# A fused attention and mixture-of-experts block: straight code for all batches, q and k transposed on TensorE, the output projection in four pieces, y transposed through the small bank

**Profiler page.** One profiled execution on the slowest core, in us unless ns is written; L12 is line 12 of the kernel. 1 busy time (PEld: TensorE's weight loads), 2 busy tenths in 40 slices (PEclk: granted clock), 3 DMA queues, 4 the chain that ended last, 5 costly groups with the idle time before them and its releaser, 6 DMA issues. The chain is left out here.

```text
span 1298.6 us, 27518 instructions
## 1 busy us (share of the span) xinstructions
PE 989.4 (76%) x9638; PEld 686.0 (53%) x9638; DVE 920.0 (71%) x2029; ACT 767.2 (59%) x1140; POOL 1026.3 (79%) x774
## 2 busy tenths in 40 slices
PE   2456676888887887878868787868888788878867
PEld 2235454556655565555645565555655566545544
DVE  4756666688768876678766877488776877687646
ACT  1357766666657665576656666476565766575611
POOL 2588999899889998799787999789988998984200
PEclk9998988889988998989889899899998899989989
DMA  4023331222232221322122322222213222222000
GB/s 181 16 58 69 56 56 36 55 50 43 49 66 49 42 50 27 74 42 50 41 43 50 50 50 46 61 51 42 50 27 65 42 50 50 59 49 42 1 17 8
DMA packets 154821, 63.75 MB, mean 49 GB/s; under 512 B 137280, under 2 KB 149568, under 8 KB 154560
## 3 DMA queue, kind: packets, MB, share of 16 engines
q1 hardware_dynamic: 154688, 61.98, 24.1%
HBM read 9.52 MB, written 2.10 MB: 9 GB/s over the span
## 5 line engine op out<-in xcount | busy, mean ns | idle before, releaser
L1073 DVE TENSOR_TENSOR pl<-pr,ph 128x2048 f16<-128x2048 f32 x128 | 341.4, 2667 | 11.4 <-POOL ph L460 11.4
L460 POOL TENSOR_SCALAR ph<-pr 128x2048 f16<-128x2048 f32 x128 | 245.3, 1916 | 102.6 <-ACT pr L511 102.5
L511 ACT ACTIVATE pr<-pr 128x1024 f32<-128x1024 f32 x256 | 262.8, 1056 | 0.0
L502 ACT ACTIVATE pr<-S 128x1024 f32<-128x1024 f32 x256 | 260.9, 1022 | 2.5 <-DVE pl L1073 2.0
L677 PE MATMUL O<-Vh,ph 128*128 128x65 f16 x2048 | 220.9, 202 | 8.5 <-DVE O_sb L1086 8.3
L660 PE MATMUL S<-QK 128*128 128x512 f16 x512 | 211.1, 412 | 12.0 <-issue 10.2
L678 PE MATMUL O<-Vl,ph 128*128 128x64 f16 x2048 | 219.8, 200 | 0.0
L679 PE MATMUL O<-Vh,pl 128*128 128x65 f16 x2048 | 219.5, 201 | 0.0
L661 PE MATMUL S<-QK,KS 128*128 128x512 f16 x512 | 207.6, 405 | 0.0
L677 PEld LDWEIGHTS O<-Vh,ph 128*128 128x128 f16 x2048 | 199.1, 103 | 13.5 <-DVE pl L1073 6.9
L678 PEld LDWEIGHTS O<-Vl,ph 128*128 128x128 f16 x2048 | 199.2, 103 | 4.6 <-issue 1.6
(11 more groups left out here) (201 smaller groups left out, 2029.5 us busy)
## 6 DMA issues: line engine op xcount, KB each, us to landing
KS<-QK SPq DMA_DIRECT2D x64, 256.0 KB, 3.6
x_in<-in_x SPq DMA_DIRECT2D x8, 256.0 KB, 3.1
QK<-qks SPq DMA_TRANSPOSE x128, 3.1
x<-in_x SPq DMA_DIRECT2D x8, 256.0 KB, 3.3
out<-hb SPq DMA_DIRECT2D x8, 256.0 KB, 2.7
pr<-in_wqkv SPq DMA_DIRECT2D x1, 1536.0 KB, 7.1
OT<-in_wg SPq DMA_DIRECT2D x1, 576.0 KB, 10.9
OT<-in_wu SPq DMA_DIRECT2D x1, 576.0 KB, 11.8
```

Of the source, the lines that this page charges most:

```text
L460: nc.gpsimd.tensor_scalar(ph[:, h % 2].rearrange("p a q -> p (a q)"), pr[:, h % 2].rearrange("p a q -> p (a q)"), 1.0, 0.0, ALU.mult, ALU. ...
L502: nc.scalar.activation(pr[:, k, 2 * u:2 * u + 2, :], S[u][:], ACT.Tanh, scale=QSCALE * QSCALE / SOFTCLAMP).then_inc(tanh_d, 1)
L511: nc.scalar.activation(half, half, ACT.Exp, scale=SOFTCLAMP * DH ** -0.5).then_inc(exp_d, 1)
L1073: V.tensor_tensor(pl[:, h % 2], pr[:, h % 2], ph[:, h % 2], ALU.subtract).then_inc(plo_rdy, 1)
```

**Starting point.**

| | before |
|---|---|
| median of three runs | 1301.73 us |
| profiled execution, own time | 1300.37 us |
| its span | 1298.6 us |
| granted clock, mean | 0.919 |
| TensorE busy | 989.4 us, 76% |
| VectorE busy | 920.0 us, 71% |
| ScalarE busy | 767.2 us, 59% |
| GpSimd busy | 1026.3 us, 79% |

**Task.**

```python
h = layernorm(x) * (1 + ca) + sa                 # x: (8, 512, 128)
t = rmsnorm(h, norm_w)
q, k, v = split_heads(t @ Wq), split_heads(t @ Wk), split_heads(t @ Wv)   # 16 heads of 64
q = head_rmsnorm(q, q_gamma); k = head_rmsnorm(k, k_gamma)
sim = tanh(q @ k.T / 50) * 50 * 64 ** -0.5
attn = softmax(sim)
x = x + ga * (merge_heads(attn @ v) @ Wo)
h = layernorm(x) * (1 + cb) + sb
x = x + gb * (routed_experts(h) + shared_expert(h))
```

**Patch.** All batches become straight code, so every wait is against a constant. The transposing DMA goes. TensorE transposes the eight 128x128 pieces of qks into M6 (seen as half precision, T16) near the start of each slot, ScalarE copies them to QK in one activation ahead of the exponential, and the projection of q and k waits for that copy. QK changes its layout. The output projection runs in four pieces of two head pairs, in slots 0, 1, 1 and 2. VectorE reads the feed-forward result from ACC earlier in slot 0, the y transposes go to M7 at the end of slot 0, and the addition that makes the output reads M7. In batch -1 the q and k projections go to M7 instead of M6.

```diff
--- before.py
+++ after.py
@@ -60,7 +60,7 @@
 ROUTE_SCALE = 2.5
 GATE_MIN = 0.25
 FFN0 = 7
-VEC_STEPS = 142
+VEC_STEPS = 86
 MAGIC = 1597463007.0
 
 
@@ -121,7 +121,7 @@
         qk = sb("qk", [P, 2, NT, 2, GW])
         sq = sb("sq", [P, 2 * GW])
         qks = sb("qks", [P, 2, 2 * GH, 2, DH], F16)
-        QK = sb("QK", [P, 2, 2, GH, SEQ], F16)
+        QK = sb("QK", [P, 2, RING, SEQ], F16)
         KS = sb("KS", [P, RING, SEQ], F16)
         Vh = sb("Vh", [P, NT, HEADS, DH + 1], F16)
         Vl = sb("Vl", [P, NT, HEADS, DH], F16)
@@ -168,6 +168,7 @@
         ACC = ps("ACC", [P, SEQ])
         M6 = ps("M6", [P, SEQ])
         M7 = ps("M7", [P, SEQ])
+        T16 = M6[:, :].bitcast(F16).rearrange("p (h t) -> p h t", t=P)
         C16 = ACC[:, :].bitcast(F16)
 
         def quiet(at, *shape):
@@ -185,7 +186,7 @@
 
         def proj_banks(b):
 
-            return (M6, ACC) if isinstance(b, int) and b < 0 else (M6, M6)
+            return (M7, ACC) if isinstance(b, int) and b < 0 else (M6, M6)
 
 
 
@@ -311,6 +312,7 @@
         xT_ps = sem("xT_ps")
         ms_ps = sem("ms_ps")
         qk_ps, v_ps = sem("qk_ps"), sem("v_ps")
+        t_ps = sem("t_ps")
         s_ps = sem("s_ps")
         o_ps = sem("o_ps")
         ot_ps = sem("ot_ps")
@@ -326,7 +328,7 @@
         qk_ev = sem("qk_ev")
         hV_rdy = sem("hV_rdy")
         v_ev = sem("v_ev")
-        t_dma = [sem(f"t_dma{i}") for i in range(2)]
+        t_ev = sem("t_ev")
         tanh_d = sem("tanh_d")
         exp_d = sem("exp_d")
         ot_rdy = sem("ot_rdy")
@@ -376,17 +378,7 @@
 
         def run(eng, slot, last_features=None, segment=None):
 
-            for b in (-1, 0, 1):
-                for h in range(HEADS):
-                    slot(b, h)
-            if segment:
-                segment(2)
-            with eng.Fori(2, NB - 2) as b:
-                for h in range(HEADS):
-                    slot(b, h)
-            if segment:
-                segment(NB - 2)
-            for b in (NB - 2, NB - 1):
+            for b in range(-1, NB):
                 for h in range(HEADS):
                     slot(b, h)
             for h in range(FFN0):
@@ -414,19 +406,9 @@
 
                         g = (h + 2) % HEADS // GH
                         hs = slice(GH * (g % 2), GH * (g % 2) + GH)
-                        for i in range(2):
-                            hold(sp, t_dma[i], 16 * (PAIRS * b + (h + 6) // 2))
-                        sp.dma_start(KS[DH:P, hs, :], QK[0:DH, g % 2, 1]).then_inc(k_swap[g], 16)
-                        sp.dma_start(KS[0:DH, hs, :], QK[DH:P, g % 2, 1]).then_inc(k_swap[g], 16)
-                    if live(b, h, 6):
-
-                        g, t, s = (h + 6) % HEADS // GH, (h + 6) % NT, HEADS * b + h
-                        hold(sp, qlo_rdy, s + 7)
-                        if t == 0 and live(b, h, -2):
-                            hold(sp, s_ps, 2 * (s + 2))
-                        sp.dma_start_transpose(QK[:, g % 2, :, :, t * P:(t + 1) * P].rearrange("p r h t -> p (r h) t"),
-                                               qks[:, (h + 6) % 2].rearrange("p n a d -> p (n a d)")
-                                               ).then_inc(t_dma[(h + 6) % 2], 16)
+                        sp.wait_ge(t_ev, HEADS * b + h + 6)
+                        sp.dma_start(KS[DH:P, hs, :], QK[0:DH, 1, hs, :]).then_inc(k_swap[g], 16)
+                        sp.dma_start(KS[0:DH, hs, :], QK[DH:P, 1, hs, :]).then_inc(k_swap[g], 16)
                 sp.sem_inc(stored, 16)
                 run(sp, slot)
                 sp.wait_ge(stored, 16 * (NB + 1))
@@ -480,7 +462,7 @@
                                                 .to_broadcast((P, 2 * GH, DH)), ALU.mult).then_inc(qn_d, 1)
                         hold(pool, qn_d, a + 1)
                         if live(b, h, 5):
-                            hold(pool, t_dma[(h + 7) % 2], 16 * (PAIRS * b + (h + 7) // 2))
+                            hold(pool, t_ps, s + 5 + 1)
                         nc.gpsimd.tensor_scalar(qks[:, (h + 7) % 2, :, 0, :],
                                                 qk[:, par, t].rearrange("p r (h d) -> p (r h) d", d=DH),
                                                 1.0, 0.0, ALU.mult, ALU.add).then_inc(qhi_d, 1)
@@ -514,6 +496,12 @@
                     i, s, c = h % GH, HEADS * b + h, b - 1
                     tile = h - FFN0
                     gate(b, tile, 0)
+                    if live(b, h, 5):
+
+                        g, t = (h + 5) % HEADS // GH, (h + 5) % NT
+                        act.wait_ge(t_ps, s + 5 + 1)
+                        nc.scalar.activation(QK[:, :, GH * (g % 2):GH * (g % 2) + GH, t * P:(t + 1) * P],
+                                             T16.rearrange("p (r h) t -> p r h t", r=2), ACT.Copy).then_inc(t_ev, 1)
                     exponential(b, h, 1)
                     if h == 1 and batch(b + 1):
 
@@ -657,8 +645,8 @@
                     r = k % RING
                     for a in range(2):
                         ks = slice((2 * u + a) * P, (2 * u + a + 1) * P)
-                        mm(S[u][:, a, :], QK[:, r // GH, 1, r % GH, ks], QK[:, r // GH, 0, r % GH, :], start=True, stop=False)
-                        last = mm(S[u][:, a, :], KS[:, r, ks], QK[:, r // GH, 0, r % GH, :], start=False, stop=True)
+                        mm(S[u][:, a, :], QK[:, 1, r, ks], QK[:, 0, r, :], start=True, stop=False)
+                        last = mm(S[u][:, a, :], KS[:, r, ks], QK[:, 0, r, :], start=False, stop=True)
                     last.then_inc(s_ps, 1)
 
                 def values(b, h):
@@ -685,11 +673,25 @@
                     ffn = batch(c) and 0 <= tile < NJ
                     if ffn and h % 2:
                         gate_up(b, tile, 0)
+                    if live(b, h, 5):
+
+                        pe.wait_ge(qlo_rdy, s + 5 + 1)
+                        if live(b, h, 7) and not first(b, 0):
+                            pe.wait_ge(v_evac, s + 8)
+                        elif live(b, h, 4):
+                            pe.wait_ge(t_ev, s + 5)
+                        for n in range(2 * GH):
+                            last = nc.tensor.transpose(T16[:, n, :],
+                                                       qks[:, (h + 5) % 2, n].rearrange("p a d -> p (a d)"),
+                                                       ident16[:])
+                        last.then_inc(t_ps, 1)
                     if ffn and h % 2 == 0:
                         gate_up(b, tile, 0)
                     if h == 2 and batch(b + 1):
 
                         pe.wait_ge(xh_rdy, NT * (b + 2))
+                        if isinstance(b, int) and b == 0:
+                            pe.wait_ge(sqa_d, 12)
                         if live(b, h, -3):
                             pe.wait_ge(ot_rdy, PAIRS * b)
                         transpose4(M7, lambda t: xh[:, t, :]).then_inc(xT_ps, 1)
@@ -699,10 +701,6 @@
                         down(b, tile - 1)
                     if h == 0 and batch(b - 2) and not (isinstance(b, int) and b > NB):
                         down(b - 1, NJ - 1)
-                    if h == 1 and batch(b - 2):
-
-                        pe.wait_ge(yT_rdy, b - 1)
-                        transpose4(ACC, lambda t: aT[:, t * P:(t + 1) * P]).then_inc(y_ps, 1)
                     if h == FFN0 + 1 and batch(c):
 
                         pe.wait_ge(cs_rdy, b)
@@ -711,7 +709,9 @@
                                                        cs[:, t].rearrange("p a e -> p (a e)"), ident16[:])
                         last.then_inc(ct_ps, 1)
                     if h == 2 and batch(c):
-                        output_projection(b, 4, PAIRS)
+                        output_projection(b, 6, PAIRS)
+                    if h == 1 and batch(c):
+                        output_projection(b, 2, 4)
                     if live(b, h, 12):
 
                         g = (h + 12) % HEADS // GH
@@ -721,10 +721,10 @@
                         if first(b, 0):
                             if live(b, h, 11):
                                 pe.wait_ge(sqa_d, s + 12)
+                        elif live(b, h, 5):
+                            pe.wait_ge(t_ev, s + 5 + 1)
                         elif live(b, h, 7):
                             pe.wait_ge(v_evac, s + 8)
-                        if isinstance(b, int) and s == 0:
-                            pe.wait_ge(sqa_d, s + 12)
                         elif live(b, h, 11):
                             pe.wait_ge(qk_ev, s + 12)
                         if isinstance(b, int) and s + 12 in range(0, HEADS, GH):
@@ -747,8 +747,8 @@
                             pe.wait_ge(qk_ev, s + 13)
                             if isinstance(b, int) and s + 12 < SQUARES_ACT:
                                 pe.wait_ge(sqa_d, s + 13)
-                        elif live(b, h, 7):
-                            pe.wait_ge(v_evac, s + 8)
+                        elif live(b, h, 5):
+                            pe.wait_ge(t_ev, s + 6)
```

(22 more changed lines are left out.)

**Effect.** The kernel now needs 2.2% less time.

The changed kernel takes 1274.52 us (median of four, 1273.69 to 1276.33) against 1302.11 us before: a ratio of 0.978, 95% interval 0.9765 to 0.9795, or 28 us less. The time lies in the range that was given, but the gain is twice the 14 us that were forecast.

The account below looks back on a forecast made before the run. Between seams GpSimd was taken to bound the kernel, at seams the chain through TensorE, ScalarE and VectorE. The sum was 1302 - 18 (straight code) + 24 (transposes) - 20 (new seam) = 1288 us, range 1262 to 1322 us.

Parts of the forecast that it names:

- forecast at +24 us: Batch seams: TensorE transposes and ScalarE eviction not fully hidden, 1.3 us for each of two or three heads, over eight seams.
- all 102.6 us of its waits for the exponential: GpSimd at the seams, heads 0 to 4: waits for ScalarE's exponentials, 102.6 us in all.
- Straight code, forecast at 18 us: Batches 2 to 5: removing the loop saves 4.5 us in each of four batches, 18 us, on the path.
- Removing the transposing DMAs, forecast to give nothing: DMA transposes: nobody's long wait, so their removal gives nothing by itself.
- The new seam, forecast at -20 us: Seams: early y transpose ends TensorE's 20.5 us wait for aT, smaller projection pieces fill its waits; together 20 us back.
- The feared slow case, 1338 us: Shared projection bank and eviction ahead of the exponential delay GpSimd 0.4 us in each of 128 heads, plus seams: 50 us more.

**Why the prediction had the direction and missed the size.**

**The main cause of the gain** is the new seam between two batches (the output projection in four pieces of two head pairs, the feed-forward result aT read early, y transposed through the bank M7), on top of straight code. Without any transposes on TensorE these two took the kernel from 1297.4 to 1267.8 us: 12 us from straight code alone and 17.6 us from the seam. **The main cause of the miss** is that at this seam the transposes of q and k on TensorE, forecast at +24 us, cost next to nothing: with them the ratio to the kernel before is 0.978, without them 0.9763, which is 2 us, with an interval of 5 us either way.

The four pieces are what keeps the transposes cheap. With only the pieces put back to two of four head pairs, the changed kernel took 1296.1 us where the kernel before took 1298.3 us on the same chip (0.9981), a loss of 26 us. That isn't a share of the 28 us: with only the loop put back it lost 23 us (0.9956), and 26 and 23 us are more than the whole gain. Stacked one on the other, the parts measure, with the time of a batch from store to store in the profiled executions:

| kernel | ratio to the kernel before | step, in us of 1302 | batches 2 to 5, us each | batch 6, us |
|---|---|---|---|---|
| before | 1 | | 150.5 | 146.0 |
| straight code alone | 0.9895 | -14 | 147.2 | 146.5 |
| and q, k transposed on TensorE | 1.0064 | +22 | 150.2 | 149.7 |
| and aT read early, y through M7 | 0.9981 | -11 | 148.6 | 146.3 |
| and four pieces: the change | 0.978 | -26 | 143.0 | 142.8 |
| straight code and new seam, q and k transposed by the DMA | 0.9763 | | 143.6 | 142.3 |
| the change with the loop put back | 0.9956 | | 148.2 | 144.2 |

The steps are differences of ratios times 1302; an interval of a step is 5 to 6 us either way. The ratios differ from the quotients of the medians given here by up to 0.0014, or 2 us. The steps hold in this order only: the parts are not additive.

**Where GpSimd waits.** The forecast put all 102.6 us of its waits for the exponential at the seams between batches. Of them 43.9 us lie behind 1122.6 us, in the last batch, and 12.9 us ahead of 224.7 us. In the changed kernel the last batch still has 43.5 us; what fell most is batches 2 to 5, from 30.7 to 11.7 us.

**Straight code, forecast at 18 us.** The size was near for the whole change and wrong for the part. Alone it gave 12 us (1285.4 against 1297.4 us); on top of everything else it gives 23 us (putting the loop back: 0.9956 against 0.978). The 18 us took the one straight batch, 146.0 us, for what a looped batch would become. Straight, batches 2 to 5 took 147.2 us each, which is 13 us in place of 18. The reason given, gaps in GpSimd's stream behind register waits, holds in part: the gaps of 0.3 us, 64 of them, vanished, but with straight code on GpSimd alone the kernel gained only 4 us (1293.2 us), while GpSimd's wait for the exponential grew from 102.5 to 115.3 us. Which of the other engines carries the rest was not shown.

**Removing the transposing DMAs, forecast to give nothing.** No run removes them without adding the transposes on TensorE, so nothing shows it by itself. All DMA traffic fell from 63.75 to 30.16 MB, and the kernel before had no long wait for these DMAs.

**Transposes on TensorE and ScalarE, forecast at +24 us, some 3 us a seam.** With the old seam they cost 22 us on top of straight code (1307.5 against 1285.4 us), 3.0 us in each of batches 2 to 5. The agreement is in part luck, since the parts were other ones. The forecast had 1.3 us in each of two or three heads. From 377 to 807 us, three seams, GpSimd's wait for exponentials was 20.5 us with straight code alone and 42.0 us with the transposes, 7 us more a seam, while its waits ahead of the squares (7.8 us) vanished. With the new seam the exponential waits were 8.7 us, and batches 2 to 5 took 143.0 us each with the transposes and 143.6 us without. What the transposes still cost there, 7 us by the profiled spans (1271.9 and 1264.5 us), lies before batch 2.

**The new seam, forecast at -20 us.** Alone, on straight code, it gave 17.6 us (1267.8 against 1285.4 us), close to that. Beside the transposes it gave 37 us (1.0064 to 0.978).

**The step that failed** is the +24 in the sum 1302 - 18 + 24 - 20. It charged the transposes in full at seams that the other part of the change had already cleared. Taken in the order straight code, new seam, transposes, the terms measure -14, -17 and +2 us, where the forecast had -18, -20 and +24. In the old seam TensorE does four head pairs in a block of 3.7 to 4.3 us, the transposes of q and k queue behind it, ScalarE's eviction waits for them (2.99 us), the exponential stands behind that eviction, and GpSimd waits 5.25 us. With pieces of 1.9 us between other work, the transposes do not queue behind a long block and GpSimd waits 1.28 us. The rows before had the parts of this: the seam's waits were read, but the order of TensorE's stream through the seam was not followed.

A second thing was left out of the sum: TensorE's clock at the seam. With the old seam and the transposes it was at 0.50 of full from 675 to 684 us, in and behind idle times of 2.7 and 2.5 us; it was low with straight code alone too (0.50 from 664 to 673 us). In the changed kernel it is 1.00 at that seam. It had come back ahead of the transposes in the old seam, so it slowed the work ahead of the block and the block's first microsecond, and not the transposes themselves. Over the whole span the difference is small: 0.950 in the changed kernel, 0.942 with the transposes and the old seam, 0.941 with only the pieces put back. What part of the 26 us is the clock and what part the order was not separated.

**The feared slow case, 1338 us,** was that the projection bank taken in turn and the eviction ahead of the exponential delay GpSimd by 0.4 us in every slot. The kernel with the transposes and the old seam, 1307.5 us, shows such a delay at the seams; in the middle of a batch of the changed kernel GpSimd takes its instructions back to back.

**What to carry to other kernels.**

Added work and a rearrangement at the same place in an in-order pipeline must not be summed as separate terms: follow each engine's stream through that place with both, since the rearrangement can be worth more with the added work (37 us here) than without it (18 us), and the added work less with the rearrangement (2 us) than without it (22 us). A long block of matrix products that nobody waits for soon, ahead of a short one that others do wait for, is worth cutting into pieces that go between other work: that was 26 us here, and the clock at the seam stayed at 1.00. A saving on the busiest engine's own stream is worth only what is left when its next wait is reached: with straight code on GpSimd alone its idle time ahead of the write of qks fell by 16 us, and the kernel gained 4 us.

**What the runs showed of the hardware that was not expected.**

- TensorE's granted clock fell from 2.4 to 1.2 GHz around idle times of a few microseconds in a busy kernel. With the transposes and the old seam it fell about 1 us after 2.68 us of idle time had ended, though TensorE was at work again, and it stayed at 0.50 for some 10 us. In the changed kernel an idle time of 1.58 us at the same seam left it at 1.00. In the changed kernel with the loop put back it was 0.50 from 656 to 662 us, in and behind 3.53 us of idle time, and eight half-precision transposes then took 1.03 us instead of 0.61 us.
- The eight transposes of a slot take 0.61 us at full clock, less than the 0.8 us estimated from the products of 512 columns.
- A GpSimd write of 128x512 takes 0.62 us where it hardly meets one and 2.54 us beside VectorE's subtraction of 128x2048. GpSimd's busy time rose by 29 us with the same 774 instructions, so the rise of its busy share (79% to 83%) is not added work.
